# A graph network with four experts: second expert layer per selected node rows, in 24 gathered tiles

**Trace summary.** The page is one execution under the profiler, slowest core; times in us unless marked ns, Lnnn a source line. Parts: engine busy times, 40 slices in busy tenths (PEclk is TensorE's granted clock), DMA queues, the critical chain, the costliest instruction groups (busy, mean ns, idle before and its releaser), DMA issues. The chain is left out here.

```text
span 1687.9 us, 24805 instructions
## 1 busy us (share of the span) xinstructions
PE 1576.7 (93%) x6606; PEld 888.3 (53%) x6617; DVE 793.2 (47%) x2169; ACT 361.8 (21%) x722; POOL 340.6 (20%) x233
## 2 busy tenths in 40 slices
PE   7999999999999999999999965999999999999970
PEld 6988754665465654665455642444444444444430
DVE  7988612111111111101121236777777776767678
ACT  2011001011000110011100121332424444444410
POOL 0000000001001100001001027545445353543300
PEclk7999999999999999999999986999999999999995
DMA  2000100001010010100120014454535354453401
GB/s 66 0 0 0 57 1 27 31 1 44 14 57 1 1 57 3 54 1 23 35 78 28 26 43 142 136 154 139 159 123 158 119 153 134 126 147 120 148 13 61
DMA packets 72006, 113.01 MB, mean 67 GB/s; under 512 B 26956, under 2 KB 27207, under 8 KB 71883
## 3 DMA queue, kind: packets, MB, share of 16 engines
q1 hardware_dynamic: 36042, 70.40, 12.3%
q0 software_dynamic: 35840, 41.15, 8.9%
HBM read 106.18 MB, written 5.18 MB: 66 GB/s over the span
## 5 line engine op out<-in xcount | busy, mean ns | idle before, releaser
L910 PE MATMUL psb<-PR,S 125*128 125x512 f32 x1352 | 597.2, 601 | 18.1 <-issue 17.6
L910 PEld LDWEIGHTS psb<-PR,S 125*128 125x128 f32 x1352 | 248.9, 191 | 327.8 <-issue 327.8
L399 DVE TENSOR_TENSOR BIASED<-ps,BB 128x512 f32<-128x512 f32 x80 | 55.3, 692 | 493.2 <-PE ps L539 493.2
L665 POOL DMA_INDIRECT X<-x_mid,IDX x160 | 274.0, 1713 | 61.0 <-issue 43.7
L724 DVE TENSOR_TENSOR PR<-X 125x256 f32 x640 | 218.2, 419 | 79.2 <-PE psb L911 79.2
L724 DVE TENSOR_TENSOR PR<-X,shared_kept 125x256 f32 x640 | 218.0, 418 | 78.7 <-PE psb L911 78.7
L206 POOL TENSOR_TENSOR X<-X,GATED 128x512 f32<-128x512 f32 x40 | 50.8, 1269 | 946.3 <-ACT GATED L248 946.3
L491 PE MATMUL ps<-AT,HH 128*128 128x512 f32 (+1 forms) x600 | 208.7, 362 | 5.7 <-DVE large L367 3.0
L491 PE MATMUL ps<-AT,HL 128*128 128x512 f32 (+1 forms) x600 | 204.9, 356 | 0.0
L528 PE MATMUL ps<-W,shared_kept 128*128 128x512 f32 x320 | 140.7, 593 | 0.8 <-DVE shared_kept L378 0.8
L528 PE MATMUL ps<-W,AG 128*128 128x512 f32 x320 | 141.2, 594 | 0.0
(11 more groups left out here) (133 smaller groups left out, 946.3 us busy)
## 6 DMA issues: line engine op xcount, KB each, us to landing
shared_kept<-in_edge_attr SPq DMA_DIRECT2D x10, 2000.0 KB
X<-in_edge_attr SPq DMA_DIRECT2D x10, 2000.0 KB
W<-in_Wl SPq DMA_DIRECT2D x8, 1024.0 KB, 5.1
W<-in_Wr SPq DMA_DIRECT2D x8, 1024.0 KB, 5.6
X<-x_mid,IDX POOLq DMA_INDIRECT x160, 7.2
X<-in_x SPq DMA_DIRECT2D x2, 1024.0 KB, 8.7
BB<-in_bl SPq DMA_DIRECT2D x8, 256.0 KB, 5.9
x_mid<-XT SPq DMA_DIRECT2D x2, 1024.0 KB, 4.2
```

Source lines behind the costliest of these rows:

```text
L399: nc.vector.tensor_tensor(BIASED[:, t % 2, :], ps[:, t % 2, :], BB[:, l, :], ALU.add).then_inc(dense_read, 1)
L665: nc.gpsimd.indirect_dma_start(out=X1[0:EP, half, j, :], out_offset=None, in_=dram["x_mid"], in_offset=bass.IndirectOffsetOnAxis(ap=IDX[0: ...
L910: nc.tensor.matmul(bank, onehot, PR[0:EP, c % 2, j, :], start=False, stop=True, skip_group_check=True)
```

**Timings so far.**

| what | value |
|---|---|
| time, median of 3 runs | 1688.4 us (1687.38 to 1689.43) |
| the profiled execution | 1689.68 us, span 1687.9 us |
| mean granted TensorE clock | 0.967 of full speed |
| TensorE (PE) busy | 1576.7 us, 93% |
| VectorE (DVE) busy | 793.2 us, 47% |
| ScalarE (ACT) busy | 361.8 us, 21% |
| GpSimd (POOL) busy | 340.6 us, 20% |
| DMA | 113.01 MB, mean 67 GB/s |

**Computes.**

```python
# x: 1250 x 512 f32; 20000 edges (src, dst), dst sorted; edge_attr: 20000 x 512
def gnn(x):                                   # 4 experts, 2 layers, top 2 of 4
    gates = softmax(x @ gate_W + gate_b); top_v, top_i = top_k(gates, 2)
    def sage_conv(h, W_l, b_l, W_r):
        aggr = segment_sum(h[src], dst) * inv_deg      # mean over incoming edges
        return aggr @ W_l + b_l + h @ W_r
    for e in range(4):
        h = x
        for l in range(2):
            h = relu(sage_conv(h, Wl[e, l], bl[e, l], Wr[e, l]))
        expert_outs.append(h)
    return sum over the two chosen experts of expert_outs * top_v
x = layernorm(x + gnn(x))
x = layernorm(x + messages(x, edge_attr))     # products over 64 paths, summed by dst
```

**Patch.** All four first layers run in a row, and their rows stay on chip (H1) and are stored to DRAM as well (hidden). The counts are transposed back into rows by destination and stored to DRAM (counts). The two chosen experts of each node are listed: by rank, and within a rank sorted by expert, padded per expert to whole tiles of 128, 12 tiles a rank, 24 in all (SLOTS). The lists are scattered to DRAM by GpSimd and read back. For each of the 24 tiles the rows of counts, of the expert's first layer and of the sum so far are gathered by indirect DMA; TensorE turns the counts, multiplies them with all ten tiles of the expert's rows (split again into high and low parts, RH and RL, in rings of 5), transposes the result, and applies the second layer. The result goes to DRAM by an indirect store, normalized in the second rank. The first load of edge rows (X2) moves from the end of the expert block to the start of the messages block.

```diff
+RANKS = 2
+TR = (NP + 3 * (P - 1)) // P
+SLOTS = RANKS * TR
+RING = NT // 2
...
+        def hidden(e, s):
+            return H1[:, bass.ds(e, 1), s, :].rearrange("p a d -> p (a d)")
+        def experts_of(eng, regs, j):
+            eng.load(regs, EXPERT[0:1, bass.ds(j, len(regs))])
+            return [eng.snap(r, min_val=0, max_val=NE - 1) for r in regs]
+        def slots(eng, body):
+            for rank in range(RANKS):
+                body(rank * TR, 0, rank - 1 if rank else None)
+                body(rank * TR + 1, 1, rank)
+                with eng.Fori(1, TR // 2 - rank) as turn:
+                    body(rank * TR + turn * 2, 0, rank)
+                    body(rank * TR + turn * 2 + 1, 1, rank)
+            body(SLOTS - 2, 0, RANKS - 1)
+            body(SLOTS - 1, 1, RANKS - 1, True)
...
+            sp.wait_ge(built, 1)
+            weights(NE - 2, 1, 0, odd_loaded)
+            for w in range(NT):
+                sp.wait_ge(rows_ready, w + 1)
+                sp.dma_start(dram["counts"][w * P:(w + 1) * P, :], ROWS[:, w % 2, :]).then_inc(rows_stored[w % 2], 16)
+            sp.wait_ge(agg_ps, len(SPANS) * KT)
+            for e in range(2):
+                weights(e, e, 1, early_loaded)
+            for e in range(NE):
+                for t in range(NT):
+                    sp.wait_ge(h1_ready, e * NT + t + 1)
+                    sp.dma_start(dram["hidden"][e * NP + t * P:e * NP + (t + 1) * P, :], H1[:, e, t, :]).then_inc(h1_stored, 16)
...
+                if e == 0:
+                    sp.wait_ge(listed, 16 * RANKS * NT)
+                    sp.dma_start(LIST[:, :, :], dram["list"].rearrange("(j p) c -> p j c", p=P)).then_inc(list_loaded, 16)
+            for j in range(SLOTS):
+                e = sp.value_load(EXPERT[0:1, j:j + 1], min_val=0, max_val=NE - 1)
+                if j > 1:
+                    sp.wait_ge(slot_read, j - 1)
+                sp.dma_start(BB[:, j % 2, :], dram["bl"][bass.ds(e, 1), 1, :].rearrange("e d -> (e d)").partition_broadcast(P)).then_inc(slot_bias[j % 2], 16)
...
+            def fetch(out, rows, j, column, loaded):
+                nc.gpsimd.indirect_dma_start(out=out, out_offset=None, in_=rows,
+                                             in_offset=bass.IndirectOffsetOnAxis(ap=LIST[:, j, column:column + 1], axis=0)).then_inc(loaded, 16)
+            def write(j):
+                pool.wait_ge(row_ready, j + 1)
+                nc.gpsimd.indirect_dma_start(out=dram["once"] if j < TR else dram["x_mid"], out_offset=bass.IndirectOffsetOnAxis(ap=LIST[:, j, 2:3], axis=0),
+                                             in_=BASE[:, j % 2, :], in_offset=None).then_inc(row_stored[j % 2], 16)
+            def base(j):
+                if j > 1:
+                    pool.wait_ge(row_stored[j % 2], 16 * (j // 2))
+                if j == TR:
+                    pool.wait_ge(row_stored[1], 16 * (TR // 2))
+                fetch(BASE[:, j % 2, :], dram["x"] if j < TR else dram["once"], j, 0, base_loaded)
+            pool.wait_ge(list_loaded, 16)
+            for stored in rows_stored:
+                pool.wait_ge(stored, 16 * (NT // 2))
+            fetch(AROW[:, :], dram["counts"].bitcast(F32R), 0, 0, arow_loaded)
+            pool.wait_ge(h1_stored, 16 * NE * NT)
+            for j in range(2):
+                fetch(OWN[:, j, :], dram["hidden"], j, 1, own_loaded[j])
+            base(0)
+            for j in range(SLOTS):
+                if j + 1 < SLOTS:
+                    pool.wait_ge(turned_ps, j + 1)
+                    fetch(AROW[:, :], dram["counts"].bitcast(F32R), j + 1, 0, arow_loaded)
+                if 0 < j < SLOTS - 1:
+                    pool.wait_ge(own_ps, j)
+                    fetch(OWN[:, (j + 1) % 2, :], dram["hidden"], j + 1, 1, own_loaded[(j + 1) % 2])
+                if j > 0:
+                    write(j - 1)
+                    base(j)
+            write(SLOTS - 1)
+            for stored in row_stored:
+                pool.wait_ge(stored, 16 * TR)
...
+            def counts_rows(w):
+                act.wait_ge(rows_ps, w + 1)
+                if w > 1:
+                    act.wait_ge(rows_stored[w % 2], 16 * (w // 2))
+                for b, (t0, nt) in enumerate(SPANS):
+                    last = nc.scalar.copy(ROWS[:, w % 2, t0 * P:(t0 + nt) * P], ps[:, b, 0:nt * P])
+                last.then_inc(rows_ready, 1)
+            act.wait_ge(low_ready, 1)
+            for w in range(KT):
+                counts_rows(w)
             act.wait_ge(gate_sub, 1)
             nc.scalar.activation(GL[:, :, :], GL[:, :, :], ACT.Exp).then_inc(gate_exp, 1)
...
+            for n in range(NE * NT):
+                act.wait_ge(dense_read, n + 1)
+                nc.scalar.activation(H1[:, n // NT, n % NT, :], BIASED1[:, n % 2, :], ACT.Relu).then_inc(h1_ready, 1)
+            regs = [act.alloc_register(f"expert_a{i}") for i in range(2)]
+            def high(j, e, s):
+                if s >= RING:
+                    act.wait_ge(part_used, j * NT + s - RING + 1)
+                act.sem_inc(waited_a, 1)
+                nc.scalar.copy(RH[:, s % RING, :], hidden(e, s)).then_inc(part_high, 1)
+            def high_of_next(j, e, s):
+                act.wait_ge(part_used, j * NT + RING + s + 1)
+                act.sem_inc(waited_a, 1)
+                nc.scalar.copy(RH[:, s, :], hidden(e, s)).then_inc(part_high, 1)
+            def turned_rows(j):
+                act.wait_ge(turned_ps, j + 1)
+                act.sem_inc(waited_a, 1)
+                for b, (t0, nt) in enumerate(SPANS):
+                    last = nc.scalar.copy(ATS[:, t0:t0 + nt, :], ps[:, 5 + b, 0:nt * P].rearrange("p (t n) -> p t n", n=P))
+                last.then_inc(turned, 1)
+            def own_rows(j):
+                act.wait_ge(own_ps, j + 1)
+                act.sem_inc(waited_a, 1)
+                nc.scalar.copy(OWT, ps[:, 4, :].rearrange("p (k n) -> p k n", n=P)).then_inc(own_read, 1)
...
+            def slot(j, half, before, last=False):
+                e, following = experts_of(act, regs, j)
+                for s in range(RING, NT):
+                    high(j, e, s)
+                if not last:
+                    for s in range(2):
+                        high_of_next(j, following, s)
+                    turned_rows(j + 1)
+                    for s in range(2, 4):
+                        high_of_next(j, following, s)
+                if before == 1:
+                    root(j - 1)
+                act.wait_ge(nearT_ps, j + 1)
+                act.sem_inc(waited_a, 1)
+                nc.scalar.copy(AGT, ps[:, 3, :].rearrange("p (k n) -> p k n", n=P)).then_inc(nearT_read, 1)
+                if not last:
+                    own_rows(j + 1)
+                    for s in range(4, RING):
+                        high_of_next(j, following, s)
+            def root(j):
+                act.wait_ge(var_ready, j - TR + 1)
+                act.sem_inc(waited_a, 1)
+                nc.scalar.activation(RSTD[:, :], RSTD[:, :], ACT.Sqrt).then_inc(std_ready, 1)
...
+            def low(j, e, s):
+                dve.wait_ge(part_high, j * NT + s + 1)
+                dve.sem_inc(waited_v, 1)
+                nc.vector.tensor_tensor(RL[:, s % RING, :], hidden(e, s), RH[:, s % RING, :].bitcast(F32), ALU.subtract).then_inc(part_low, 1)
+            def finish(rank, j, half, between):
+                mine = LIST[:, bass.ds(j, 1), :].rearrange("p a c -> p (a c)")
+                dve.wait_ge(slot_ps, j + 1)
+                dve.sem_inc(waited_v, 1)
+                dve.wait_ge(slot_bias[half], 8 * (j - half) + 16)
+                dve.sem_inc(waited_v, 1)
+                at = j * 2 if rank == 0 else (j - TR) * 6 + TR * 2
+                def then(n, ins):
+                    ins.then_inc(made, 1)
+                    dve.wait_ge(made, at + n)
+                    dve.sem_inc(waited_v, 1)
+                then(1, nc.vector.tensor_tensor(BIASED, ps[:, half, :], BB[:, half, :], ALU.add))
+                dve.sem_inc(slot_read, 1)
+                then(2, nc.vector.tensor_scalar(BIASED, BIASED, 0.0, None, ALU.max))
+                between()
+                row = BASE[:, half, :]
+                dve.wait_ge(base_loaded, 16 * (j + 1))
+                dve.sem_inc(waited_v, 1)
+                added = nc.vector.scalar_tensor_tensor(row, BIASED, mine[:, 3:4].bitcast(F32), row, ALU.mult, ALU.add)
+                if rank == 0:
+                    added.then_inc(row_ready, 1)
+                    return
+                then(3, added)
+                then(4, nc.vector.bn_stats(STATS[:, :], row))
+                then(5, nc.vector.bn_aggr(MV[:, :], STATS[:, :]))
+                nc.vector.tensor_scalar(RSTD[:, :], MV[:, 1:2], EPS, None, ALU.add).then_inc(var_ready, 1)
+                dve.wait_ge(std_ready, j - TR + 1)
+                dve.sem_inc(waited_v, 1)
+                then(6, nc.vector.reciprocal(RSTD[:, :], RSTD[:, :]))
```

(213 more changed lines are left out.)

265 lines of the change are left out of this document (144 added, 121 removed).

**Effect.** Run time went down by 3.7%.

The changed kernel takes 1626.42 us (median; 1625.05 to 1628.8), the kernel before 1688.91 us in the same comparison: a ratio of 0.9633, 95% interval 0.9621 to 0.9645. The profiled execution has a span of 1624.1 us against 1687.9, at a mean granted clock of 0.954 against 0.967. TensorE is busy 1456.8 us (1576.7 before), VectorE 939.7 us (793.2), ScalarE 500.3 us (361.8), GpSimd 391.2 us (340.6), and the DMA moves 167.27 MB (113.01).

What follows compares the result with a forecast made beforehand. It took TensorE to bound the expert loop: 495 us replaced by 24 tiles at 17.5 us (420) saves 75 us; after give-backs about 37 us is saved from 1688.4, giving 1652 us, between 1605 and 1725.

Steps and rivals of the forecast that it cites:

- What the loop before cost: Expert loop of the kernel before: TensorE-bound, 775 us; first layers 280 us stay, 495 us is replaced.
- The tile, 17.5 us forecast: Gathered second-layer tiles: each takes about 17.5 us, so 24 take 420 us, saving 75 us.
- 14.5 us of TensorE's work: Each gathered tile: dense layer 7 us, count and f32 transposes, twenty aggregation matmuls, together about 14.5 us, 348 for 24.
- 1.3 us because the second five parts come at VectorE's pace: Aggregation in each tile: rings of five prepare only the first half ahead; the second half costs about 1.3 us more.
- 1.7 us for normalization, semaphores, register loads and gathers: Path between gathered tiles: second-rank normalization, semaphores, register loads and gathers bring a tile to about 17.5 us.
- the f32 transposes: Each gathered tile on TensorE: about eight f32 transposes, counted within the 14.5 us with no price of their own.
- 37 us forecast as saved: Whole kernel: about 37 us saved from 1688.4, to about 1652 us; chance of faster 0.70.
- What is given back, 37 us forecast: Around the tiles: count transposes 11 us, list waits about 4, store-and-gather gap about 12, messages block opening about 10.
- Turning the counts into rows and listing them: Added work for counts and lists: 100 count transposes cost 11 us, waits for the lists about 4.
- the gap in which the last rows are stored and gathered: Between first layers and gathered tiles: storing and gathering the last first-layer rows costs about 12 us.
- the opening of the messages block: Start of messages block: last indirect store and edge load no longer ahead cost about 10 us.
- The forecast's way to a slower kernel: Gathered tiles: count gathers or end chain cost 4 us more, or clock drops; about 1740 us; slower chance 0.27.

**Why the direction was right and the gain larger than forecast.**

**Main cause.** The kernel is 62 us faster because the second expert layer is a dense layer for 24 tiles of rows instead of 40, and TensorE's order bounds the expert block before and after. 16 passes of 6.87 us are 110 us. With nothing else changed than 16 passes left out of the kernel before, one-column matmuls in their place, it took 1592.6 us, 98 us less; the one-column matmuls cost about 13 us, and 110 less 13 is 97. The other parts of the change take back about 46 us, by the stretches of the two profiled executions (110 less 64). With 40 gathered tiles the changed kernel took 1876.3 us, so neither the gathering nor the first layers in a row are the gain; at 15.6 us a tile, about 28 tiles would be even with the kernel before.

**What the loop before cost: nearly right.** The forecast put the four first layers at 280 us, from 7 us a tile, and what the change replaces at 495. The 6.97 us between the first two blocks of eight matmuls, on which the 7 us rest, is the longest such distance; most others are 6.87. So the first layers took 274.8 us (276.6 where they now stand alone), and the stretch that was replaced was 497.7.

**The tile, 17.5 us forecast: too long.** It was summed from 14.5 us of TensorE's work, 1.3 us because the second five parts come at VectorE's pace, and 1.7 us for normalization, semaphores, register loads and gathers. The first two came out as a sum, 15.45 us measured in the first rank against 15.8, with some luck: the f32 transposes, for which the sum left about 2 us without naming a price, took 1.0, and a wait of 0.55 us for ScalarE's copy of the turned aggregate was not in it. The last is the mis-sized term: nothing was left for it in the first rank, and 1.1 us in the second, where ScalarE takes the square root ahead of a copy that TensorE waits for (1.68 us of idle time instead of 0.55). The mean tile was 386.4 / 24 = 16.1 us, and 24 times the difference of 1.4 us is 34 us, more than the whole miss of 26 (37 us forecast as saved, where its own terms, 75 less 37, make 38; 62 to 64 measured).

**The aggregation in tiles gains nothing.** Less its dense layer a tile takes 16.1 - 6.9 = 9.2 us, 221 us for 24, against 223 us for the four aggregations of all 40 tiles before. For 24 tiles of 40 it could have been 134 us; the difference goes into turning the counts in each tile, the transposes, and the parts that come at the splitting's pace. With the low parts cut to two columns the kernel took 1602.0 us, 24 less, so about 1 us of each tile is the low part's.

**What is given back, 37 us forecast: 44 measured.** Turning the counts into rows and listing them took 12.8 us (forecast 15), the gap in which the last rows are stored and gathered 13.0 (12), the opening of the messages block 18.3 us more (10). In the last, two waits were each worth about as much as the forecast for all: the first edge rows, which came 9.7 us after VectorE was ready for them (loading them ahead again gave 8 us, 1618.1 us), and a DRAIN of 7.9 us that GpSimd makes at the end of the expert block after its indirect transfers, while every other engine waits (with 40 tiles the DRAIN was 4.39 us, and the opening 3.5 us shorter). The second had not been thought of.

**The forecast's way to a slower kernel didn't come about.** It needed the gathers or the copies at a tile's end to cost 4 us more, or idle gaps to lower the clock. The gathers of count rows land in time (TensorE waits 0.4 us for them in all 24 tiles), and the granted clock is 0.99 over the tiles.

The f32 matmuls are what makes a dense pass dear. The first half of a tile's dense layer, four f32 matmuls of 512 columns, takes 3.48 us, 0.87 each, and the aggregation's matmuls of the faster format are 0.23 us apart where nothing holds them; what a dense layer in that format would take, no run here shows. The Trainium skill, FP8 and Floating Point Precision, section TensorE Precision Notes, has true FP32 as four passes through the array; the ratio of 3.8 in this trace agrees.

**What to carry to other kernels.**

Where one engine's order bounds a loop, price a new form by that engine's work per unit times the number of units, and add the other engines' steps only where the old trace or a dependence puts them on the path: register loads, semaphores and gathers that run a tile ahead cost nothing here. Work that is taken from the end of a pass may have covered a load; leaving out the last four passes of each expert in the kernel before gave 66 us, leaving out four in the middle 98. At a border between blocks look at what each engine still has to finish, GpSimd's DRAIN and loads that are no longer ahead among them, since all engines pay for it.

**What the runs showed of the hardware.**

GpSimd's DRAIN at the end of a block with indirect transfers is long: 7.90 us at the end of the expert block, also in the runs without low parts, with thin ones, and with the edge rows ahead; 1.24 us in the kernel before, whose expert block has none; and 21 to 25 us at the end of the messages block with its 160 gathers, where it is off the path. It isn't a matter of their number alone: with 40 tiles, and so 64 transfers more, it was 4.39 us. What sets it stays open.

The code ahead of a loop can slow the loop. With 10 subtractions of VectorE and 10 matmuls of TensorE less in each tile's code, the unchanged messages block took 30 us more: VectorE's next instruction came 2.7 to 5.2 us after each branch back to the start of its loop, where it otherwise takes under 0.3 us, 106 packets of instructions were loaded instead of 59, and TensorE, which needs VectorE's products, waited up to 6 us a turn. With the instructions kept but thin, it was as before. The Trainium skill, Runtime: NRT & Kernel Launch, section Instruction fetch mechanics, says that a taken branch whose target lies outside the code at hand forces a fetch before execution goes on; these waits and packets agree with that, though no run here moved the loop without changing the code ahead of it, and none shortened the program of one engine alone.
